# Windowed attention on eight cores: both head kinds in one score group, value products that give turned heads, probability rows scaled on GpSimd

**Profiler page.** One profiled execution on the slowest core, in us unless ns is written; L12 is line 12 of the kernel. 1 busy time (PEld: TensorE's weight loads), 2 busy tenths in 40 slices (PEclk: granted clock), 3 DMA queues, 4 the chain that ended last, 5 costly groups with the idle time before them and its releaser, 6 DMA issues.

```text
span 396.7 us, 5950 instructions; the slowest of 8 cores (392.4 to 396.7 us)
## 1 busy us (share of the span) xinstructions
PE 334.7 (84%) x1889; PEld 226.5 (57%) x1889; DVE 308.7 (78%) x504; ACT 257.5 (65%) x513; POOL 199.1 (50%) x237
## 2 busy tenths in 40 slices
PE   4964885988759765758889999999999999999965
PEld 3731332335314221425568887888888888887844
DVE  3657989898898999895677879789697897875722
ACT  2657393895835565223664887968778787787743
POOL 5004874598579896485162806428173472522000
PEclk9955596897979999896959999999999999999998
DMA  7760000000000000000000000000000000000000
GB/s 137 234 158 2 0 2 1 0 0 0 0 2 0 1 1 0 0 0 2 0 0 2 4 2 0 2 1 2 2 0 2 2 1 2 17 2 13 2 13 13
DMA packets 10333, 6.14 MB, mean 15 GB/s; under 512 B 4817, under 2 KB 9407, under 8 KB 10303
## 3 DMA queue, kind: packets, MB, share of 16 engines
q1 hardware_dynamic: 9863, 5.57, 5.5%
q0 software_dynamic: 144, 0.07, 0.2%
q10 hardware_dynamic: 296, 0.13, 0.1%
HBM read 5.31 MB, written 0.52 MB: 15 GB/s over the span
## 4 chain that ended last, share of the span: by engine, by line
PE 57%; DVE 24%; issue 8%; ACT 7%; POOL 2%; DMA 1%; ACTq 0%; POOLq 0%; DVEq 0%
PE bank L1566 13%; DVE hst L1091 11%; PE dbu L1605 8%; DVE dbu L1085 6%; PE bank L1643 4%; PE bank L1518 4%; PE bank L1639 4%; PE bank L1681 3%; PE bank L1704 3%; ACT dA L641 3%; PE bank L1751 2%; PE bank L1685 2%; PE bank L1633 2%; DVE hT L1173 1%; PE bank L1712 1%
## 5 line engine op out<-in xcount | busy, mean ns | idle before, releaser
L506 POOL TENSOR_TENSOR hst<-hst,cs 128x1024 f32<-128x1024 f32 x32 | 75.2, 2353 | 35.8 <-DVE hst L1091 33.1
L1091 DVE TENSOR_TENSOR_SCAN hst<-dA,dbu 128x1024 f32<-128x1024 f32 x32 | 73.2, 2286 | 3.2 <-ACT dA L641 2.1
L1518 PE MATMUL bank<-hst,ident 128*128 128x512 f32 x128 | 68.0, 662 | 3.0 <-DVE z L1111 3.0
L1566 PE MATMUL bank<-wqkv,hT 128*128 128x512 f32 x144 | 50.8, 467 | 4.2 <-DVE rot_b L1198 4.2
L870 ACT ACTIVATE pr<-bank,nb,rn 128x128 f32<-128x128 f32 x128 | 48.6, 478 | 3.9 <-DVE nb L1225 3.8
L641 ACT ACTIVATE dA<-delta,a_neg 128x510 f32<-128x510 f32 x64 | 42.3, 709 | 6.1 <-DVE hst L1091 4.7
L1518 PEld LDWEIGHTS bank<-hst,ident 128*128 128x128 f32 x128 | 27.3, 215 | 31.5 <-issue 24.7
L1085 DVE TENSOR_TENSOR dbu<-du,bank 128x1024 f32<-128x1024 f32 x32 | 39.3, 1228 | 6.7 <-PE bank L1493 3.7
L646 ACT ACTIVATE cs<-bank 128x512 f32<-128x512 f32 x32 | 18.9, 590 | 34.7 <-POOL hst L506 18.3
L557 POOL TENSOR_TENSOR rot_a<-rot_a,rot_b 128x512 f32<-128x512 f32 x32 | 40.5, 1277 | 1.7 <-DVE rot_b L1198 1.2
L1493 PE MATMUL bank<-parts,sel 96*128 96x512 bf16 x32 | 14.0, 437 | 31.5 <-DVE dbu L1085 31.5
(11 more groups left out here) (183 smaller groups left out, 725.9 us busy)
## 6 DMA issues: line engine op xcount, KB each, us to landing
wqkv_whole<-in_wqkv SPq DMA_DIRECT2D x2, 768.0 KB, 6.5
w_whole<-in_w SPq DMA_DIRECT2D x2, 341.0 KB
wo<-in_wo SPq DMA_DIRECT2D x1, 512.0 KB
out<-so SPq DMA_DIRECT2D x4, 128.0 KB, 1.8
xin<-in_x SPq DMA_DIRECT2D x2, 128.0 KB, 3.6
w_in<-in_W_in SPq DMA_DIRECT2D x1, 256.0 KB, 6.0
wmod<-in_wmod SPq DMA_DIRECT2D x1, 256.0 KB, 3.8
xin<-in_x SPq DMA_DIRECT2D x1, 256.0 KB, 6.9
```

Source lines behind the costliest of these rows:

```text
L506: pool.tensor_tensor(tile, tile, cs[n % 2][:, :].unsqueeze(1).broadcast_to([128, HALVES, TOK]), ALU.mult).then_inc(hc_done, 1)
L1091: dve.tensor_tensor_scan(hst[n % RING][:, :, :].rearrange("p k s -> p (k s)"), dA[n % 2][:, :, :, :].rearrange("p k b s -> p (k b s)"), db ...
L1518: last = pe.matmul(yp[k][:, :], ident[:, :], hst[n % RING][:, k, :], start=(n == 0), stop=(n == STATE - 1))
L1566: last = pe.matmul(out, left[i], right[j], start=start and n == 0, stop=stop and n + 1 == len(pairs))
```

**Timings so far.**

| what | before |
|---|---|
| median of 3 runs | 397.0 us |
| profiled execution | 398.51 us |
| span of its slowest core (core 7) | 396.7 us |
| spans of all cores | 392.4 to 396.7 us |
| granted TensorE clock over the span, core 7 | 0.905 of full speed |
| TensorE matmul busy | 334.7 us (84%) |
| VectorE busy | 308.7 us (78%) |
| ScalarE busy | 257.5 us (65%) |
| GpSimd busy | 199.1 us (50%) |

**Computes.**

```python
def local_attention(q, k, v):                 # 8 heads of 64, windows of 64, each sees the one before too
    ...
    sim = jnp.einsum('bhwid,bhwjd->bhwij', bq, bk)
    sim = jnp.where(mask, -jnp.finfo(sim.dtype).max, sim)
    attn = jax.nn.softmax(sim, axis=-1)
    out = jnp.einsum('bhwij,bhwjd->bhwid', attn, bv)
    return out.reshape(b, h, n, d)

def _layer(x, wqkv, qs, ksc, wo, lg, lb, w1, b1, w2, b2):
    h = shift_token(x)
    q, k, v = jnp.split(h @ wqkv, 3, axis=-1)
    ...
    q = l2norm(q) * qs
    k = l2norm(k) * ksc
    q, k = rotary_xpos(q, k)
    o = local_attention(q, k, v)
    x = x + o.transpose(0, 2, 1, 3).reshape(b, n, INNER) @ wo
    h = shift_token(x)
    ...                                        # layer norm, gated feed-forward, x = x + h @ w2 + b2
```

**Change tried.** The scores of even and odd heads of a tile are now issued as one group, which alternates between the two partition halves. The value product has `vs` as its stationary operand and the turned probabilities moving, so its output is the heads already turned, even heads on partitions 0 to 63 and odd heads on 64 to 127 of one bank for each tile. The ones column, `normalise` and `turn_heads` are gone. In their place VectorE sums each probability row in SBUF and takes the reciprocal, and GpSimd multiplies the probability rows by it before TensorE turns them. ScalarE copies the heads out of `op`. The call lists of all four compute engines are in a new order, in which the near tile of item b + 1 is scored and its value product made within slot b. VectorE's list per slot begins with `rotate(b + 1, 1, 0)`, `maxima(b, 1, 0)`, two `keep_probs`, and ends with work of items b + 1 to b + 3.

```diff
@@ -1229,23 +1261,19 @@
 
                 q = 4 * e + part(t, hp)
                 dve.wait_ge(tp_done, q + 1)
-                after(dve, o_done, q - 1)
+                after(dve, o_done, 2 * e + t)
                 dve.tensor_copy(pT[hp][:, :, :].rearrange("p k j -> p (k j)"),
                                 tb[hp][:, :]).then_inc(pT_done, 1)
 
-            def normalise(e, t, hp):
+            def row_sums(e, t, hp):
 
                 q = 4 * e + part(t, hp)
-                o4 = op[hp][:, 0:4 * (DH + 1)].rearrange("p (k d) -> p k d", k=4)
-                dve.wait_ge(o_done, q + 1)
-                after(dve, on_done, q - 1)
-                dve.reciprocal(rd[hp][:, :], o4[:, :, DH]).then_inc(rd_done, 1)
-                dve.wait_ge(rd_done, q + 1)
-                after(dve, to_done, 2 * (e - 1) + t + 1)
-                dve.tensor_tensor(
-                    on[t][:, :].rearrange("p (k s d) -> p k s d", k=4, s=2)[:, :, hp, :],
-                    o4[:, :, 0:DH], rd[hp][:, :].unsqueeze(2).broadcast_to([128, 4, DH]),
-                    ALU.mult).then_inc(on_done, 1)
+                dve.wait_ge(p_done, q + 1)
+                after(dve, rd_done, q - 1)
+                dve.tensor_reduce(rs[hp][:, :], pr[hp][:, :, :], AX.X, ALU.add).then_inc(rs_done, 1)
+                dve.wait_ge(rs_done, q + 1)
+                after(dve, pn_done, q - 1)
+                dve.reciprocal(rd[hp][:, :], rs[hp][:, :]).then_inc(rd_done, 1)
 
             def residual(e):
 
...
@@ -584,6 +586,13 @@
                     k3, k3, rn[e % 2][t][:, HEADS:].unsqueeze(2).broadcast_to([128, HEADS, DH]),
                     ALU.mult).then_inc(kn_done, 1)
 
+            def scale_probs(e, t, hp):
+
+                q = 4 * e + part(t, hp)
+                pool.wait_ge(rd_done, q + 1)
+                pool.tensor_tensor(pr[hp][:, :, :], pr[hp][:, :, :],
+                                   rd[hp][:, :].unsqueeze(2).broadcast_to([128, 4, 128]), ALU.mult).then_inc(pn_done, 1)
...
@@ -873,10 +898,10 @@
 
             def keep_heads(e, t):
 
-                act.wait_ge(to_done, 2 * e + t + 1)
+                act.wait_ge(o_done, 2 * e + t + 1)
                 after(act, wo_done, e - 1)
                 act.activation(oT[e % 2][:, :, t * 128:(t + 1) * 128],
-                               tb[t][:, :].rearrange("p (k c) -> p k c", k=4), ACT.Copy).then_inc(oT_done, 1)
+                               op[t][:, :].rearrange("p (k c) -> p k c", k=4), ACT.Copy).then_inc(oT_done, 1)
...
@@ -1618,87 +1654,88 @@
                 pe.wait_ge(kn_done, 2 * e + t + 1)
 
                 after(pe, kT_done, 2 * e + t)
-                after(pe, *((oT_done, 2 * e - 1) if t else (pT_done, 4 * e - 3)))
+                after(pe, pT_done, 4 * e - 3 + 2 * t)
                 turn(tb[0], rot_a[t][:, 1, :]).then_inc(tk_done, 1)
 
-            def scores(e, t, hp):
-
-
-                q = 4 * e + part(t, hp)
-                rows = slice(64 * hp, 64 * hp + 64)
-                qe, ke = qT[e % 2], kT[e % 2]
-                after(pe, p_done, q - 1)
-                pe.wait_ge(qT_done, 2 * e + 1 + t)
-                pe.wait_ge(kT_done, 2 * e + 1 + t)
+            def mask_scores(t, hp):
+
                 pe.matmul(sc[hp][:, :], identb[:, :],
                           mask[:, t, :].unsqueeze(1).broadcast_to([128, 4, 128]),
                           start=True, stop=False, skip_group_check=True)
+
+            def scores_near(e):
+
+                qe, ke = qT[e % 2], kT[e % 2]
+                after(pe, p_done, 4 * e)
+                pe.wait_ge(qT_done, 2 * e + 1)
+                pe.wait_ge(kT_done, 2 * e + 1)
+                for hp in range(2):
+                    mask_scores(0, hp)
                 for k in range(4):
                     cols = slice(k * 128, (k + 1) * 128)
-                    if t == 0:
+                    for hp in range(2):
+                        rows = slice(64 * hp, 64 * hp + 64)
                         last = pe.matmul(sc[hp][:, cols], qe[rows, k, 0:128], ke[rows, k, 0:128],
                                          start=False, stop=True, skip_group_check=True)
-                    else:
+                        if k == 3:
+                            last.then_inc(s_done, 1)
+
+            def scores_far(e):
+
+                qe, ke = qT[e % 2], kT[e % 2]
+                pe.wait_ge(p_done, 4 * e + 2)
+                pe.wait_ge(qT_done, 2 * e + 2)
+                pe.wait_ge(kT_done, 2 * e + 2)
+                for hp in range(2):
+                    mask_scores(1, hp)
+                for k in range(4):
+                    cols = slice(k * 128, (k + 1) * 128)
+                    for hp in range(2):
+                        rows = slice(64 * hp, 64 * hp + 64)
                         for w in range(2):
                             last = pe.matmul(sc[hp][64 * w:64 * w + 64, cols],
                                              qe[rows, k, 128 + 64 * w:192 + 64 * w],
                                              ke[rows, k, 64 + 64 * w:192 + 64 * w],
                                              start=False, stop=True, skip_group_check=True)
-                last.then_inc(s_done, 1)
+                        if k == 3:
+                            last.then_inc(s_done, 1)
 
             def turn_probs(e, t, hp):
 
                 q = 4 * e + part(t, hp)
-                pe.wait_ge(p_done, q + 1)
-
+                pe.wait_ge(pn_done, q + 1)
 
                 turned = (kT_done, qT_done)[hp]
+                pe.wait_ge(turned, min(2 * e + 2 + t, 2 * ITEMS))
                 if t:
                     pe.wait_ge(pT_done, q - 1)
-                    pe.wait_ge(turned, min(2 * e + 3, 2 * ITEMS))
-                else:
-                    pe.wait_ge(turned, 2 * e + 2)
-                    after(pe, oT_done, 2 * e - 1 + hp)
                 turn(tb[hp], pr[hp].rearrange("p k j -> p (k j)")).then_inc(tp_done, 1)
 
-            def values(e, t, hp):
-
-                q = 4 * e + part(t, hp)
-                pe.wait_ge(pT_done, q + 1)
+            def values(e, t):
+
+                pe.wait_ge(pT_done, 4 * e + 2 * t + 2)
                 pe.wait_ge(vs_done, 2 * e + t + 1)
 
-                if t:
-                    pe.wait_ge(on_done, q - 1)
-                else:
-                    after(pe, *((ahf_done, e) if hp else (aln_done, e)))
-                    if e == 0:
-
-                        pe.wait_ge(*((ln2_done, PAIRS) if hp else (hn2_done, PAIRS)))
+                after(pe, *((ahf_done, e) if t else (aln_done, e)))
+                if e == 0:
+
+                    pe.wait_ge(*((ln2_done, PAIRS) if t else (hn2_done, PAIRS)))
                 for k in range(4):
-                    h = 2 * k + hp
-                    cols = slice(k * (DH + 1), (k + 1) * (DH + 1))
-                    if t == 0:
-                        last = pe.matmul(op[hp][:, cols], pT[hp][:, k, :], vs[e % 2][:, 0, h, :],
-                                         start=True, stop=True)
-                    else:
-                        for w in range(2):
-                            last = pe.matmul(op[hp][64 * w:64 * w + 64, cols],
-                                             pT[hp][:, k, 64 * w:64 * w + 64],
-                                             vs[e % 2][:, 1 + w, h, :], start=True, stop=True)
+                    for hp in range(2):
+                        h = 2 * k + hp
+                        rows = slice(64 * hp, 64 * hp + 64)
+                        if t == 0:
+                            last = pe.matmul(op[0][rows, k * 128:(k + 1) * 128], vs[e % 2][:, 0, h, :], pT[hp][:, k, :],
+                                             start=True, stop=True)
+                        else:
+                            for w in range(2):
+                                at = k * 128 + 64 * w
+                                last = pe.matmul(op[1][rows, at:at + 64], vs[e % 2][:, 1 + w, h, :],
+                                                 pT[hp][:, k, 64 * w:64 * w + 64], start=True, stop=True)
                 last.then_inc(o_done, 1)
 
-            def turn_heads(e, t):
-
-                pe.wait_ge(on_done, 4 * e + 2 * t + 2)
-
-                pe.wait_ge(pT_done, 4 * e + 3 + t)
-                if t:
-                    pe.wait_ge(qT_done, min(2 * e + 4, 2 * ITEMS))
-                turn(tb[t], on[t]).then_inc(to_done, 1)
-
             def project(e):
 
-                pe.wait_ge(on_done, 4 * e + 4)
                 pe.wait_ge(oT_done, 2 * e + 2)
                 for k in range(4):
                     last = pe.matmul(op[0][:, 0:SEQ], wo[:, e // BATCH, k, :], oT[e % 2][:, k, :],
...
@@ -1803,85 +1840,81 @@ (the call order of TensorE in one slot)
-                    query_key(b + 1, 1, 1)
-                if has(b):
-                    scores(b, 1, 0)
-                if has(b - 1):
-                    norm_center(b - 1)
-                if has(b):
-                    turn_probs(b, 0, 0)
-                    turn_probs(b, 0, 1)
```

(174 more changed lines are left out.)

107 lines of the change are left out of this document (56 added, 51 removed).

**After the run.** New time over old: 0.950, so faster.

The changed kernel takes 377.3 us (median of 4 runs, 376.5 to 379.0) against 397.3 us: ratio 0.950, 95% interval 0.946 to 0.955. That is 20.0 us less. The forecast was 384 us. In one of the four runs of the first experiment the cores of one die ran at a lower clock and it took 402.5 us, so its time is that of the other three.

What follows compares the result with a forecast made beforehand. TensorE was taken to bound the attention loop, 24.1 us a period falling to 21.7; about seven periods saving 2.2 us each give 15 us, less 2 us for start and drain: 384 us, range 375 to 393.

Steps and rivals of the forecast that it cites:

- TensorE sets the pace before: Attention loop before: TensorE busy throughout a 24.11 us steady period at full clock, the chain of waits being TensorE alone.
- The two turns of heads taken off TensorE, 0.87 us: TensorE's list per item: two turns of heads disappear, saving 0.87 us together.
- Near value products, 0.66 us less: Near value products: 16 records at 0.064 us each, 1.02 us instead of 1.68, saving 0.66 us.
- Far value products, up to 0.4 us dearer: Far value products, two groups of 0.62 us: their order changes and may lose up to 0.4 us.
- Scores of even and odd heads overlapping, 1.1 us less: Score products on different partition halves: overlap could save up to 2.1 us; about half counted, 1.1 us.
- The sum of TensorE's work, 21.7 us a period: Loop period on TensorE: 24.1 - 0.87 - 0.66 - 1.1 + 0.2 = 21.7 us.
- VectorE as nearly a second limit: VectorE per period: loses four products, gains four row sums, 20.6 us busy; takes part of a larger TensorE gain.
- GpSimd's added step between exponentials and turn hidden by the new order: GpSimd's four products fit its 12.7 us free, 3.2 us each; the deeper order has to hide the extra hop.
- Two microseconds taken back for a longer start and drain: Start and end of the attention loop: 2 us lost to a longer start and a drain with the extra hop.
- Seven periods: Attention loop: about seven periods run at TensorE's pace, each saving 2.2 us, giving 15 us.

Runs made afterwards that it cites:

- the first experiment: The changed kernel with each score group issuing the even heads' products first and then the odd heads', instead of alternating: 381.7 us, ratio 0.961.

**Why the prediction was right on the side and too small in size.**

The main cause of the 20 us is that TensorE does less in each of the 8 items, about 3.9 us less of 24.1; a second one is TensorE's clock at the start of the attention stage, worth some 4.4 us. TensorE set the pace of the attention loop before (busy for all of a 24.11 us period) and still nearly does (21.25 of 22.27 us). The run that shows it: with the new call order kept, but 3.0 of the 3.9 us put back by issuing scores apart and value products twice, the kernel took 394.6 us, against 377.3 us for the changed kernel and 397 to 398 us before. In that run the clock at the start was a little lower again (0.93 to 0.99 from 195 to 222 us), so the two shares may overlap and are not to be added.

- **TensorE sets the pace before: right.** Its period showed no wait.
- **The two turns of heads taken off TensorE, 0.87 us: right** (0.85). **Near value products, 0.66 us less: right in size** (0.63; they take 1.02 us), with some luck. The price was that of 16 records of the far scores, 1.02 us, taken as 0.064 us a record; but 32 such records in one group took only 1.52 us, so half of the 1.02 belongs to the group and not to its records, and nothing shows that value products are made up the same way. **Far value products, up to 0.4 us dearer: wrong**, they got 0.1 us cheaper.
- **Scores of even and odd heads overlapping, 1.1 us less: half of what was measured**, 2.31 us. Two effects were in it. Even and odd heads on different partition halves overlap nearly in full: alternating instead of one kind after the other brought the near products from 1.64 to 1.10 us and the far ones from 1.52 to 1.03, together 1.03 us, about what had been counted. And two groups in the place of four saved 1.3 us more, which the prediction had not counted: in the kernel before a near group of 8 records took 1.09 us, where 8 further ones in the same group cost 0.55. The Trainium skill (TensorEngine Tiling (Array Packing), Key Properties) says that tiles operate independently and that a change of tiling mode drains the engine; the first is what the trace shows, and the half microsecond per entry fits the second, but no run isolated the drain. The half microsecond does not hold for every small product: in the kernel before two far value groups (64 columns, all 128 rows) took 1.08 us back to back at the first item (212.42 to 213.50 us) and 2 x 0.62 us apart later, only 0.16 us more.
- **The sum of TensorE's work, 21.7 us a period: wrong in two terms that nearly cancel by luck.** The cut was 3.9 us, not 2.4, but the sum let TensorE run without waits, and it got 1.9 us of them. Hence 22.3 us, a saving of 1.84 us. The forecast took 2.2, less than its own sum gives (2.4), without a number for the difference. When only the overlap of the scores was undone, 1.03 us of work returned and the period grew by 0.47 us.
- **VectorE as nearly a second limit: neither shown nor ruled out.** It was busy for 20.1 us a period (forecast 20.6). Taking the row sums from 0.68 to 0.17 us each left the kernel at 378.0 us, but VectorE's busy time fell by only 0.2 us in that run, so this does not test VectorE's list as a whole.
- **GpSimd's added step between exponentials and turn hidden by the new order: right.** With its product cut from 1.04 to 0.24 us the period stayed at 22.4 us. Whether the old order would have hidden it was not tried. What the old order does not bear is the paired scores: with them alone, put where the second score group of each tile had stood, the kernel took 444.8 us.
- **Two microseconds taken back for a longer start and drain: this step failed, and it is the largest miss.** Up to the first item's output (the last addition to its rows) 9.7 us were gained. After the sixth output it was 2.5 us, less than two periods' saving, so a somewhat longer drain is not ruled out; the start is what failed. About half of the start's gain is TensorE's clock: before, it fell to 1.2 GHz twice after stretches with gaps, around 179 and 199 us, and stood some 17 us at that level; needless matmuls in those gaps kept it up (1.00 from 195 to 222 us on all eight cores) and brought the old kernel from 397.8 to 393.4 us. The Trainium skill (TensorE: Matmul & The Clock Gate, HAM oscillation) describes idle gaps that lower the clock for the work after them; these traces agree: TensorE had stood still for 2.9 us and then for 3.2 us when the clock fell first. The other half fits the shorter work of the first items, but is not isolated: with most of that work back in the new order, the first output came at 230.7 us (median core), against 225.4 with the change and 235.1 before, at a clock of 0.93 to 0.99 from 195 to 222 us against 0.99 to 1.00.

So the forecast of 384 us was 7 us too high. Seven periods gave 12.9 us where 15 had been counted, and start and end gave some 7 us where 2 had been taken back. The prediction read one steady period well and multiplied it, but it took the transition from the Mamba stage to the loop as a cost, without looking at the clock there, which the page of before shows dipping to six and five tenths at about 180 and 200 us.

**What to carry to other kernels.**

Price a change of a software-pipelined loop in three parts, fill, period and drain, and read the granted clock in the fill: a gap there costs twice, once as a wait and once as slow work behind it. When products use half of TensorE's rows, put all of them in one group and alternate the halves: here the entry into a group cost 0.5 us, about as much as 8 further near records in it. For products that use half of the columns only, joining two groups was worth 0.16 us, and alternation was not tested. A cut on the pacing engine returns in full only until waits for the others appear; here half of 3.9 us reached the period.

**What the runs showed of the hardware.**

A tiny VectorE operation can take as long as what GpSimd does at that time. The 128x4 TENSOR_SCALAR above took 153 to 1137 ns, and GpSimd's products over 128x512 take 1.04 and 1.28 us; the real row sum, a TENSOR_REDUCE over 128x512, took nearly the same each time in the changed kernel:

```profile
L1273 DVE TENSOR_REDUCE rs<-pr x32: 668/675/687, 190.0 to 351.1; 128x4 f32<-128x512 f32 x32
```

At the start of attention the kernel before has the same thing on its critical chain, a TENSOR_SCALAR of 0.29 us that ran for 2.38 us beside a GpSimd product (timeline):

```profile
168.96 2.34 POOL L506 TENSOR_TENSOR hst<-hst,cs 128x1024 f32<-128x1024 f32 x1 [2.82 <-DVE hst L1091]
169.07 2.38 DVE L1173 TENSOR_SCALAR hT<-xf 64x255 fp32r<-64x255 f32 x1
```

The Trainium skill (SBUF — State Buffer, Who interferes with whom) says that `tensor_scalar` can take the port pair that VectorE shares with GpSimd, so the later of the two waits for the whole of the other, and that `tensor_reduce` on trn2 never does; both agree with these lines. For an experiment this means that the engine's busy time has to be read again after the operation is taken away. Replaced by a TENSOR_SCALAR over 128x4, the row sums left VectorE busy for 20.6 us a period; replaced by a short TENSOR_REDUCE of 174 ns, for 19.9 us against 20.1, since other small operations took longer.
